# A second attention's products copied out by two engines, its halves split from SBUF, and gates turned beside the values

### What is the reference?

```python
def attn(x, w_q, w_k, w_v, w_o):              # second attention
    q, k, v = (proj(w) for w in (w_q, w_k, w_v))
    scores = einsum('bhqd,bhkd->bhqk', q, k) / sqrt(16)
    out = einsum('bhqk,bhkd->bhqd', softmax(scores), v)
    return einsum('bse,oe->bso', out, w_o)
def routed(x, W, Wr, A, B):                   # both layers, cut
    base = einsum('btd,od->bto', x, W)        # the second adds a bias
    gates = softmax over the two largest of x @ Wr.T   # scattered over 8 experts
    h = einsum('btd,erd->bter', x, A)
    return base + 2 * einsum('bter,bte,eor->bto', h, gates, B)
x = x + attn(lora_attention(x), ...)
x = x + routed(routed(x, ...), ...)
```

### What does the change do?

The products of a unit (banks pv0 to pv3) were copied out by ScalarE as the high half, each quarter followed by DVE's subtraction from the same banks. Now ScalarE and DVE each copy two quarters, unsplit, to `o2_f` in SBUF, and the banks are free after that; ScalarE then makes the high half from `o2_f`, DVE the low half. On DVE the copies stand at the front of a unit, before the softmax of its first scores. The gates of the routed layers (G0, G1) are turned between second scores and turned values of a unit, G1 one unit later than before; the hidden layer's halves move with them. The ring goes on after `sv` in the bank of `sk`. The probabilities' low halves count on a semaphore of their own; the low half of the turned values comes after them. ScalarE and GpSimd ask for new weights after `sq` and `sv` instead of after each of three. In the tail, blocks of the last but one chunk are put between those of the last, and the last chunk is stored in four parts.

```diff
-for _name in ORDER:
-    _bank = 0 if _name[0] == "pv0" else _bank
+for _at, _name in enumerate(ORDER):
+    if _name[0] == "pv0":
+        _bank = 0
+    elif _at and ORDER[_at - 1][0] == "sv":
+        _bank = USE["sk", ORDER[_at - 1][1]][0]
...
         # TensorE: taken
                 if name[0][:2] == "pv":
-                    pe.wait_ge(o2_ok, name[1] * 4 + 4)
+                    pe.wait_ge(o2_act, name[1] * 2 + 2)
+                    pe.wait_ge(o2_dve, name[1] * 2 + 2)
...
         # TensorE: unit
-                if c > 1 and hb == 0:
-                    turn_gates(1, c - 2)
-                if u:
+                else:
                     values2(u - 1)
                 scores2(u, 1)
+                if c > 1 and hb == 1:
+                    turn_gates(1, c - 2)
+                if c and hb == 2:
+                    turn_gates(0, c - 1)
+                if u == 0:
+                    lora_o(CHUNKS - 1)
                 taken(("sv", u))
                 turn(("svT", u), lambda t: v_f[:, tile(t)])
...
                 if c and hb == 2:
-                    turn_gates(0, c - 1)
-                    middle(c - 1)
+                    for j in range(KC):
+                        base(0, j, c - 1)
+                        up(0, j, c - 1)
...
         # TensorE: tail
-            for j in range(KC):
+            base(1, 0, c - 1)
+            base(1, 1, c - 1)
+            turn_gates(1, c - 1)
+            out2(0, c)
+            up(1, 0, c - 1)
+            up(1, 1, c - 1)
+            for j in (1, 2, 3):
                 out2(j, c)
-            turn_gates(1, c - 1)
-            for j in (0, 1):
-                base(1, j, c - 1)
-                up(1, j, c - 1)
+            base(1, 2, c - 1)
+            up(1, 2, c - 1)
             logits(0, c)
             down(0, c)
             turn_logits(0, c)
-            for j in (2, 3):
-                base(1, j, c - 1)
-                up(1, j, c - 1)
+            base(1, 3, c - 1)
+            up(1, 3, c - 1)
+            for j in range(3):
+                base(0, j, c)
             turn_gates(0, c)
-            middle(c)
+            for j in range(3):
+                up(0, j, c)
+            base(0, 3, c)
+            up(0, 3, c)
...
         # ScalarE
             def attention_out2(u):
                 for b in range(BANKS):
                     full((f"pv{b}", u))
-                for r in range(4):
-                    copy(of_pair(o_hi, u % KC, r), by_pair(r)).then_inc(o2_hi_ok, 1)
+                if u:
+                    act.wait_ge(o2_ok, u)
+                for r in (0, 1):
+                    copy(of_pair(r), by_pair(r)).then_inc(o2_act, 1)
+
+            def attention_hi2(u):
+                act.wait_ge(o2_act, u * 2 + 2)
+                act.wait_ge(o2_dve, u * 2 + 2)
+                copy(o_hi[:, u % KC, :], o2_f[:, :]).then_inc(o2_hi_ok, 1)
...
         # DVE
-            def attention_lo2(u):
-                for r in range(4):
-                    dve.wait_ge(o2_hi_ok, u * 4 + r + 1)
-                    tt(of_pair(o_lo, u % KC, r), by_pair(r), f(of_pair(o_hi, u % KC, r)), ALU.subtract)\
-                        .then_inc(o2_ok, 1)
+            def attention_out2(u):
+                for b in range(BANKS):
+                    full((f"pv{b}", u))
+                if u:
+                    dve.wait_ge(o2_ok, u)
+                for r in (2, 3):
+                    nc.vector.tensor_copy(of_pair(r), by_pair(r)).then_inc(o2_dve, 1)
...
+            def attention_lo2(u):
+                dve.wait_ge(o2_hi_ok, u + 1)
+                tt(o_lo[:, u % KC, :], o2_f[:, :], f(o_hi[:, u % KC, :]), ALU.subtract).then_inc(o2_ok, 1)
+
+            def probs_lo2(u, h):
+                dve.wait_ge(p_hi_ok, soft2(u, h) + 1)
+                tt(half(p2_lo, h), half(pT2, h), f(half(p2_hi, h)), ALU.subtract).then_inc(p2_ok, 1)
...
         # DVE: unit
+                if u:
+                    attention_out2(u - 1)
                 softmax_first2(u, 0)
...
-                if c > 1 and hb == 0:
+                softmax_second2(u, 0)
+                if c > 1 and hb == 1:
                     gated(1, c - 2)
+                if c and hb == 2:
+                    gated(0, c - 1)
+                softmax_first2(u, 1)
                 if u:
                     attention_lo2(u - 1)
-                softmax_second2(u, 0)
-                softmax_first2(u, 1)
-                values_lo2(u)
...
                 softmax_second2(u, 1)
                 probs_lo2(u, 0)
                 probs_lo2(u, 1)
+                values_lo2(u)
...
         # GpSimd: unit
-                if c > 1 and hb == 0:
+                if c > 1 and hb == 1:
                     hidden2(1, c - 2)
+                if c and hb == 2:
+                    hidden2(0, c - 1)
                 if u < UNITS - 1:
-                    for which in ("sk", "sq", "sv"):
-                        refill(which, u + 1)
+                    refill("sq", u + 1)
+                    refill("sv", u + 1)
```

More of the change, by code:

```diff
@@ L69, in ring_order @@
             o += [(n, STEPS - 1) for n in ("ho", "y0", "y1", "y2", "y3")]
-            o += [("svT", u)] + [(f"b{j}", CHUNKS - 1) for j in range(KC)]
         else:
-            if c > 1 and hb == 0:
-                o += [("G1", c - 2)]
-            o += [(f"pv{b}", u - 1) for b in range(BANKS)] + [("svT", u)]
+            o += [(f"pv{b}", u - 1) for b in range(BANKS)]
+        if c > 1 and hb == 1:
+            o += [("G1", c - 2)]
+        if c and hb == 2:
+            o += [("G0", c - 1)]
+        if u == 0:
+            o += [(f"b{j}", CHUNKS - 1) for j in range(KC)]
+        o += [("svT", u)]
         if u < UNITS - 1:
@@ L79, in ring_order @@
                   [("R0", c - 1), ("A0", c - 1), ("L0", c - 1)],
-                  [("G0", c - 1)] + [(f"m{j}", c - 1) for j in range(KC)],
+                  [(f"m{j}", c - 1) for j in range(KC)],
                   [("R1", c - 1), ("A1", c - 1), ("L1", c - 1)]][hb]
@@ L84, in ring_order @@
     c = CHUNKS - 1
-    o += [(f"pv{b}", UNITS - 1) for b in range(BANKS)] + [(f"out{j}", c) for j in range(KC)]
-    o += [("G1", c - 1), ("f0", c - 1), ("f1", c - 1), ("R0", c), ("A0", c), ("L0", c), ("f2", c - 1), ("f3", c - 1)]
-    o += [("G0", c)] + [(f"m{j}", c) for j in range(KC)]
+    o += [(f"pv{b}", UNITS - 1) for b in range(BANKS)]
+    o += [("f0", c - 1), ("f1", c - 1), ("G1", c - 1)] + [(f"out{j}", c) for j in range(KC)] + [("f2", c - 1)]
+    o += [("R0", c), ("A0", c), ("L0", c), ("f3", c - 1)]
+    o += [("m0", c), ("m1", c), ("m2", c), ("G0", c), ("m3", c)]
     o += [("R1", c), ("A1", c), ("L1", c), ("f0", c), ("f1", c), ("f2", c), ("G1", c), ("f3", c)]
@@ L258, in build @@
             sT2 = sb("sT2", [P, TILES * GROUP, T], of=second)
+            o2_f = sb("o2_f", [P, CT], of=second)
             sc2, pT2 = (sb(n, [P, 2, TILES * GROUP, T], of=second) for n in ("sc2", "pT2"))
@@ L291, in build @@
         s2_full, s2_evac, sT2_free = sems("s2_full s2_evac sT2_free")
-        zeroed, q2_hi_ok, k2_hi_ok, v2_hi_ok, o2_hi_ok, o2_ok = sems("zeroed q2_hi_ok k2_hi_ok v2_hi_ok o2_hi_ok o2_ok")
+        zeroed, q2_hi_ok, k2_hi_ok, v2_hi_ok, o2_act, o2_dve, o2_hi_ok, o2_ok, p2_ok = sems(
+            "zeroed q2_hi_ok k2_hi_ok v2_hi_ok o2_act o2_dve o2_hi_ok o2_ok p2_ok")
         a1_hi_ok, a1_ok, a2_hi_ok, routing, d_ok, route_exp, gating, gate_ok, h2_hi_ok, h2_ok = sems(
@@ L312, in by_head, with of_pair @@
             return att[:, b, :].rearrange("p (a g t) -> p g a t", a=TILES, g=GROUP)
-        def of_pair(o, hb, r):
-            return o[quarter(r), hb, :].rearrange("p (a b t) -> p b a t", a=TILES, b=4)
+        def of_pair(r):
+            return o2_f[quarter(r), :].rearrange("p (a b t) -> p b a t", a=TILES, b=4)
         def by_pair(r):
@@ L411, in _ @@
             store_out(CHUNKS - 2)
-            store_out(CHUNKS - 1)
-            sp.wait_ge(stored, 16 * CHUNKS)
+            last = CHUNKS - 1
+            for j in range(KC):
+                use = f"f{j}", last
+                sp.wait_ge(ring_free[USE[use][0]], FREED[use])
+                sp.dma_start(chunk_of(outT, last)[:, j * CT:(j + 1) * CT], x1[last % 2][:, j, :]).then_inc(stored, 16)
+            sp.wait_ge(stored, 16 * (last + KC))
         @block.tensor
@@ L562, in values2 @@
                 out = [opened((f"pv{b}", u)) for b in range(BANKS)]
-                pe.wait_ge(p_ok, soft2(u, 1) + 1)
+                pe.wait_ge(p2_ok, u * 2 + 2)
                 taken(("svT", u))
@@ L577, in out2 @@
                 out = opened(name)
-                pe.wait_ge(o2_ok, (c + 1) * KC * 4)
+                pe.wait_ge(o2_ok, (c + 1) * KC)
                 full(name, block_of(out, name, (o_hi, o_lo)))
@@ L621, in up @@
                                  (h2_hi[:, layer, :], h2_lo[:, layer, :]), False, True))
[L623 to L628, removed]
-                for j in (2, 3):
-                    base(0, j, c)
-                    up(0, j, c)
             def unit(u):
```

(67 more changed lines are left out.)

### What does the profiler show before the change?

The page is one execution under the profiler, slowest core; times in us unless marked ns, Lnnn a source line. Parts: engine busy times, 40 slices in busy tenths (PEclk is TensorE's granted clock), DMA queues, the critical chain, the costliest instruction groups (busy, mean ns, idle before and its releaser), DMA issues.

```text
span 1965.0 us, 29768 instructions
## 1 busy us (share of the span) xinstructions
PE 1816.0 (92%) x11680; PEld 1495.2 (76%) x11680; DVE 1290.3 (66%) x1950; ACT 863.4 (44%) x1496; POOL 986.1 (50%) x712
## 2 busy tenths in 40 slices
PE   6689999999999999999999999999878789789888
PEld 5578888878888878888887888877767677667666
DVE  4897767677677676777667776775656554464643
ACT  4335444444444443444444444444555544554531
POOL 6446565665666655665565656654124324314230
PEclk9899999999999999999999999999769889779889
DMA  5223232332332323232323233223122212312311
GB/s 170 61 69 88 90 98 77 86 106 86 101 93 80 94 78 112 87 88 87 94 86 103 85 90 97 86 75 98 51 82 67 60 41 76 102 33 73 103 41 43
DMA packets 77322, 164.11 MB, mean 84 GB/s; under 512 B 8832, under 2 KB 9088, under 8 KB 76160
## 3 DMA queue, kind: packets, MB, share of 16 engines
q1 hardware_dynamic: 77184, 162.21, 27.8%
HBM read 153.78 MB, written 8.39 MB: 83 GB/s over the span
## 4 chain that ended last, share of the span: by engine, by line
PE 77%; DVE 13%; ACT 4%; issue 3%; POOL 3%; DMA 1%; POOLq 0%; SPq 0%; ACTq 0%; DVEq 0%
PE ring L421 23%; PE ring L422 22%; PE ring L423 22%; DVE o_lo L1191 2%; PE att L492 2%; ACT sT L712 2%; PE ring L457 2%; PE att L421 2%; PE att L423 2%; PE att L422 1%; PE ring L569 1%; POOL w_lo L1378 1%; POOL act_lo L1378 1%; DVE sc L1126 1%; DVE s_max L1108 1%
## 5 line engine op out<-in xcount | busy, mean ns | idle before, releaser
L1378 POOL TENSOR_TENSOR w_lo<-raw,w_hi 128x512 fp32r<-128x512 f32 (+1 forms) x472 | 693.3, 1481 | 619.9 <-ACT w_hi L712 619.7
L421 PE MATMUL ring<-act_hi,w_hi 128*128 128x512 f32 x1200 | 488.9, 407 | 22.7 <-POOL w_lo L1378 16.3
L422 PE MATMUL ring<-act_hi,w_lo 128*128 128x512 f32 x1200 | 481.0, 401 | 0.0
L423 PE MATMUL ring<-act_lo,w_hi 128*128 128x512 f32 x1200 | 480.0, 400 | 0.0
L712 ACT ACTIVATE w_hi<-raw 128x512 fp32r<-128x512 f32 (+1 forms) x472 | 310.6, 677 | 89.6 <-PE ring L423 47.9
L421 PEld LDWEIGHTS ring<-act_hi,w_hi 128*128 128x128 f32 x1200 | 235.0, 196 | 76.0 <-issue 15.7
L421 PE MATMUL ring<-o_hi,w_hi 128*128 128x512 f32 x704 | 278.5, 396 | 13.8 <-DVE o_lo L1080 8.1
L1378 POOL TENSOR_TENSOR q_lo<-roping,q_hi 128x512 fp32r<-128x512 f32 x128 | 166.1, 1298 | 242.4 <-ACT q_hi L712 242.4
L422 PE MATMUL ring<-o_hi,w_lo 128*128 128x512 f32 x704 | 276.2, 392 | 0.0
L423 PE MATMUL ring<-o_lo,w_hi 128*128 128x512 f32 x704 | 276.2, 392 | 0.0
L423 PEld LDWEIGHTS ring<-act_lo,w_hi 128*128 128x128 f32 x1200 | 233.1, 194 | 51.2
(11 more groups left out here) (122 smaller groups left out, 2599.1 us busy)
## 6 DMA issues: line engine op xcount, KB each, us to landing
raw<-in_stream SPq DMA_DIRECT2D x232, 320.0 KB, 2.9
raw<-in_stream SPq DMA_DIRECT2D x240, 256.0 KB, 2.6
raw<-in_xT SPq DMA_DIRECT2D x16, 256.0 KB, 2.7
y_T<-y_acc SPq DMA_DIRECT2D x4, 1024.0 KB, 4.9
raw<-y_T SPq DMA_DIRECT2D x16, 256.0 KB, 3.1
x<-in_xT SPq DMA_DIRECT2D x16, 256.0 KB, 3.3
out_T<-x SPq DMA_DIRECT2D x4, 1024.0 KB, 4.4
roping<-in_idx SPq DMA_DIRECT2D x1, 768.0 KB, 7.0
```

The lines of the kernel that those rows point to most:

```text
L421: nc.tensor.matmul(out, w[0], x[0], start=start, stop=False)
L422: nc.tensor.matmul(out, w[1], x[0], start=False, stop=False)
L423: return nc.tensor.matmul(out, w[0], x[1], start=False, stop=stop)
L1378: return nc.gpsimd.tensor_tensor(out, whole, f(hi), ALU.subtract)
```

### What were the times without the change?

| | |
|---|---|
| median of 3 | 1969.19 us (1967.74 to 1970.48) |
| profiled execution | 1966.77 us, span 1965.0 us |
| PE busy | 1816.0 us (92%), DVE 1290.3 (66%), ACT 863.4 (44%), POOL 986.1 (50%) |
| granted clock 0 to 1450 us | 0.98, PE busy 1387.98 of 1450 us |
| L423, 128x512 product, whole kernel | 400 ns (x1200) |

### What was expected?

TensorE was taken to bound the second stage, from about 1480 us on. Waits saved, 49.5 us, plus 5 us of clock, less 12 us given back, made 1969 - 42 = 1927 us, range 1900 to 1954.

### What happened to the run time?

The edit saved 2.5% of the run time.

The changed kernel takes 1920.49 us (median of 4, 1919.18 to 1923.52) where the kernel before, run beside it, takes 1969.56. The ratio is 0.9754, 95% interval 0.9737 to 0.9771: 2.5% faster. The forecast of 1927 us and its range held; the sizes of several terms behind it, and the reason of one, did not.

The account below looks back on a forecast made before the run.

Parts of the forecast that it names:

- The step that read every gain from TensorE's waits: Second stage: TensorE sets the time, DVE is busy about half; waits its in-order stream can't fill give 49.5 us.
- 5 us of clock: Second stage: with fewer gaps the granted clock, 0.80 in a stretch, rises a little; 5 of 28 us counted.
- The turned values: First ring bank after the second attention's products: freed by plain copies on two engines, saving 24 of 31.2 us.
- The gates: Gates turned beside the values: 12 of 19.1 us for h_lo, 5 of 8.5 for gate_x, 4.5 before products saved.
- The tail: In the tail, two base blocks before the output blocks cover the 4.0 us wait for o_lo.
- What was given back: DVE starts the softmax 2 to 3 us later, ScalarE copies once more, some waits move on: 12 us lost.
- the case for the other side: Delayed softmax makes each of 15 products wait 3 to 4 us; with later refills, 1975 us; slower 0.05.

### Why was the prediction right, and where its steps failed?

**The cause.** The change makes the kernel 49 us faster, 1969.56 to 1920.49 us, mainly because the four PSUM banks that TensorE's results go through in turn (the ring) come free after two plain copies on each of two engines, 1.2 us on ScalarE and 1.4 on DVE side by side, instead of after four low-half subtractions behind ScalarE's copies. With that part alone undone the kernel took 1958.71 us, 37 us by the ratios, and TensorE's wait for the last subtraction stood at 36.5 us again, where it is 0.5 us with the change. The moved gates are the second cause: with them alone put back the kernel took 1948.77 us, 25 us by the ratios, and the wait for the hidden layer's low half was 27.6 us against 7.5. Added alone to the kernel before, the two come in the same order: 23 us for the copies, 11 for gates and tail together, each with the later refills of weights in it, which cost time (below). The tail's order has no measurable share (1923.41 us with it put back).

**Where TensorE stands idle.** The step that read every gain from TensorE's waits held: its gaps in the second stage fell by 40.6 us, and the same products took 6.4 us less at a mean granted clock of 0.88 in place of 0.85. The forecast was a net 37.5 us of gaps and 5 us of clock. For the clock it set the first of three products in this stage, 430 ns, against the third over the whole kernel, 400; the first over the whole kernel takes 407, so 23 ns and not 30 was there to win.

**The turned values.** Turning the values is what opened the first bank behind the products, and of its waits the forecast counted 24 of 31.2 us. Four waits of the first chunk were missing from that sum, because the second stage was taken to begin at 1480 us; it begins at 1345, and the whole wait was 37.1 us in 15 times. All but 0.5 us of it went. This was the largest term and it was too small twice: by the window and by the share.

**The gates.** The forecast counted 12 us of the waits for the hidden layer's low halves (h_lo), 5 of those for the gates (gate_x) and all 4.5 ahead of the products. From 1345 us on the first fell from 20.5 to 7.5 us and the other two are gone, 26 us in all against 21.5. So the mechanism was right: turned beside the values, the gates have the unit's projections to cover what follows them. It isn't free, though, and the forecast named no such cost: the moved gates bring new waits of 4.4 and 3.2 us ahead of the products, and the second scores wait 4.0 us more; with the gates put back these are gone. A wait of 5.5 us for ScalarE's copy of the logits is new too, but it doesn't come from the gates: it stands with gates or tail put back and is gone only with the products split from the banks again.

**The tail.** The forecast counted 4.0 us. The wait became one of 1.8 us for ScalarE's copies, and the kernel with the old tail took the same time within the interval; this term was too large.

**What was given back: the step that failed.** The forecast took off 12 us because DVE, now waiting for the products first, would start the softmax later, and ScalarE had one more copy. The waits did appear: ahead of the products 9.5 became 16.6 us, ahead of the second scores 12.1 became 19.2. But with the products split from the banks as before, and no copies at the front of DVE's unit, they stayed at 16.6 and 18.8 us, so the copies aren't what makes them. For most of it the reason is a line of the diff that was taken for a detail: new weights are asked for after two of the three projections instead of after each. GpSimd then splits three pieces in one run, 4.88 us in a unit of the first chunk, just when DVE makes the low halves of the probabilities (p_lo). Those took 1327 ns each on average instead of 671, and in that unit the two together 2.68 us instead of 1.46. With the old refills alone back in the changed kernel they took 671 ns again, the waits ahead of products and second scores fell to 11.7 and 15.7 us, and the kernel took 1906.14 us, about 17 us less by the ratios. So the change holds a gain of about 37 + 25 us in products and gates and a loss of about 17 in the refills: 45 us, against 48 us by its own ratio.

That the sum came out near is in part luck. Of the waits that the forecast counted on, 66.6 us went against its 49.5; those that grew or are new add up to 28.5 us against its 12. Later refills it had named only in the case for the other side, by which each of 15 products would wait 3 to 4 us and the whole gain be eaten: four waited 4.15 us each, where they had waited 2.4 before, and two more 4.4 and 3.2, the latter two through the gates.

The Trainium skill says in "SBUF — State Buffer", section "Who interferes with whom", that a DVE instruction with two SBUF inputs contends with a GpSimd instruction that reads SBUF, and that DVE with at most one SBUF input outside the two-port modes doesn't. The traces agree: the subtraction that makes p_lo, with both inputs in SBUF, went from 671 to 1327 ns and GpSimd's split of a 128x512 piece from 1291 to 1460, while the low halves of the values, subtracted with one input in PSUM, took 410 ns right behind them, against 420 before.

**What stays open.** With the refills back, the products of the first chunk still wait 11.7 us and the second scores 15.7, above the 9.5 and 12.1 of before. The traces say where this lies. The values' low halves, now last in DVE's unit, stand for 0.75 us between p_lo and the products, which wait 0.57 us longer each; moved forward they took 0.6 us from each of the four waits. The second scores have two waits of about 2 us that they don't have with the gates put back. Neither was tried on top of the old refills. The refills moved on ScalarE and GpSimd at once: 4.9 of the 17 us are four times what two p_lo got longer, and for the rest the doubled subtractions and ScalarE's moved copies weren't separated. The bank rule after `sv` wasn't tried by itself.

### What carries over to other kernels?

Where TensorE opens a buffer behind a chain on other engines, find what the release truly needs: here a plain copy by two engines side by side frees the bank, and the splitting can follow from SBUF. Before a big edit is priced by its headline, price its small lines too, above all those that move when GpSimd works; moved refills cost about 17 us here, nearly half of the 37 us that the products gained. And when a wait grows after a change, compare the mean length of the same instruction before and after: a doubled length points to the cause where the list of waits only names the last in the chain. Then take the one line back and measure, as the length alone doesn't say what it costs.

### What did the runs show of the hardware?

That DVE and GpSimd slow each other was not expected of this change. The subtraction that makes p_lo took 648 to 694 ns in the kernel before and 650 to 2056 in the changed one, where GpSimd's splits stand beside it. With the old refills back it took 647 to 694 again, and the same kind of subtraction at another place, o_lo, went from 683 ns to 1058 on average and 2051 at the longest.

Record lengths of pipelined products hide what the clock does. In the changed kernel's timeline:

```profile
1394.72 0.63 PE L435 MATMUL ring<-act_hi,w_hi 128*128 128x512 f32 x1
1395.15 0.63 PE L436 MATMUL ring<-act_hi,w_lo 128*128 128x512 f32 x1
...
1396.11 0.40 PE L436 MATMUL ring<-act_hi,w_lo 128*128 128x512 f32 x1
1396.34 0.40 PE L437 MATMUL ring<-act_lo,w_hi 128*128 128x512 f32 x1
```

The first two start 0.43 us apart, at a granted clock of 0.50; the last two 0.23 us, at 1.00: the two levels, 1.2 and 2.4 GHz. The lengths differ only as 0.63 to 0.40. The clock had been 1.00 until TensorE stood still for 4.15 us, waiting for the values' low halves, and was 0.50 when it went on at 1383.37 us. A change in clock is better priced by the distance of starts than by mean lengths such as 430 and 400 ns.
